# Graph 0's attention products moved directly behind the score groups in TensorE's order

## The chip, the cores and the metric

The kernel runs on all 8 cores of one Trainium2 chip, each core with two of the 16 graphs. The metric is the device time in microseconds (us) of the slowest core, as the median of some runs.

## The reference

For each graph (512 nodes, 384 features) two blocks run one after the other, each on a normalised and clipped input, each added to the residual:

```
h = max(layernorm(x), 0);  x = x + attention(h, adj)      # 12 heads of width 32
h = max(layernorm(x), 0);  x = x + mixing(h, adj)         # 2 layers

attention: q,k,v = h@Wq+bq, h@Wk+bk, h@Wv+bv ; s = q.k/sqrt(32) + beta*adj
           p = softmax(where(adj > 0, s, -9e15)) ; out = p @ v          (per head)
mixing layer: u = h.h^T/sqrt(384); d = softmax(u)*adj; a = d/sum(d)
           ctx = upper(a)@(h Wl+bl) + diag(a)*(h Ws+bs) + lower(a)@(h Wr+br)
           h = relu(layernorm(ctx)*g + b)
```

## The kernel before

Every engine's program is written out by hand and runs in order; semaphores tie the engines together. The attention of a graph is 48 units (12 heads by 4 tiles of 128 nodes). Unit n = 16m + 4t + g is head 4m+g, rows of tile t. The program of each engine is a loop over slots; slot n has on TensorE, in this order: the scores of unit n+2, the pieces whose slot number lies in the first half, the turn of unit n-1, the pieces of the second half.

The steps of a unit in graph 0, with the names used below:

- **group n** (TensorE, L549): scores of units n to n+3, twelve matmuls on strips of 32 rows, issued once in four slots (6, 10, 14, ...) after a wait for mask n-1.
- **mask n** (VectorE, L722): scores out of PSUM with the mask and the row minimum. In VectorE's order it stands in slot n-2.
- **exp n** (ScalarE, L603), in slot n.
- **turn n** (TensorE, L455, four 128x128 transposes into one of two banks), in slot n+1. It waits for exp n and for take n-2.
- **take n** (ScalarE L615, or VectorE L734 for twelve of the units): the turned block out of PSUM, in slot n+2 of that engine.
- **product k** (TensorE, L494, 32 matmuls on strips of 32 columns): units 4k to 4k+3 times v. It waits for take 4k+3. The kind is "pv".
- **copy k** (ScalarE, L673) takes the product; **output turn k** (TensorE, L500, one transpose, kind "ot") waits for it; **division k** (VectorE, L836 and L842) waits for the output turn; GpSimd L1003 adds it to the residual.

Between them stand the pieces that prepare other work: query and key projections of both graphs (kind "qk", TensorE L449, high half by ScalarE L666, low half by VectorE L819) and graph 1's normalised input (kind "h1": three transposes, ScalarE L655, VectorE L813). Units of graph 1 follow from slot 46.

The place of a piece is a table of numbers:

```
put("pv", 0, 7, 10, 15.4, ...)     # product 0 of graph 0 in slot 7, product 1 in slot 10, ...
```

The other engines get the same step later by a fixed number of slots (ScalarE: pv 1.1, qk 0.9, h1 0.8; VectorE: ot 0.1, qk 1.2, h1 0.9). The same numbers give the PSUM banks: up to slot 49 all pieces share two banks in turn (6 and 7), in order of their slots. A piece waits until the piece two places ahead of it in that order has been read:

```
elif before:
    pe.wait_ge(emptied[before[0]], PER[before[0]] * before[1] + before[2] + 1)
```

Of the kernel before, what the change touches and what calls it, by code (L numbers as in the profile page):

```python
# [96 lines left out]
def put(kind, b, *slots, first=0):  # L97

    for k, slot in enumerate(slots):
        SLOTS[kind, b, first + k] = slot  # L100
# [26 lines left out]
put("v", 1, 49.2, 49.4, 51.8, 52.5)  # L127
put("mk", 1, 30.4, 49.1, 49.6, 56.3)
put("qk", 1, 21.3, 23.6, 25.6, 29.4, 37.4, 41.4)
put("pv", 0, 7, 10, 15.4, 18.8, 26.8, 31.6, 34, 38.6, 44.3, 44.3, 46.7, 50.1)  # L130
put("ot", 0, 11.4, 19.2, 20.6, 27.5, 27.6, 36.5, 38.8, 40.3, 46.3, 47.2, 48.9, 53.2)
put("xt", 0, 54, 54.1, 57.3, 57.4, 70.3, 74.9, 75.7, 75.9)
put("pv", 1, 55.4, 59.7, 67.4, 67.4, 74.1, 74.2, 81.3, 88.1, 88.3, 93.5, 97.5, 106)
put("ot", 1, 64.8, 67.7, 70.1, 74.1, 76.6, 81.1, 88.4, 89, 89.2, 95.6, 101.5, 109.6)
# [997 lines left out]
```

## Time and profile before

| | us |
|---|---|
| median of 3 runs | 305.11 (303.61, 305.11, 309.69) |
| span of the profiled execution, slowest core (core 0) | 303.3 |
| spans of the eight cores | 300.8 to 303.3 |
| TensorE busy | 286.0 (94%) |
| VectorE busy | 246.8 (81%) |
| ScalarE busy | 181.3 (60%) |
| GpSimd busy | 143.8 (47%) |

The span runs from the first to the last instruction of a core. The page's chain that ended last is 71% TensorE. Matmuls overlap and their ends are modelled, so the distance from one start to the next says more of TensorE's cost than a busy time does. Graph 0's attention fills about 23 to 103 us of the span; the units of graph 0 are turned between 26 and 93 us.

### The profile page before, as it was taken

The page shows a single profiled execution, that of the slowest core. Times are in us where ns is not written, and L with a number is a line of the kernel's source. Part 1 is how long each engine was busy: PE and PEld are TensorE (multiplying, and loading weights), DVE is VectorE, ACT ScalarE, POOL GpSimd, SP SyncE. Part 2 cuts the span into 40 slices and gives each one's busy share as a digit, 9 for nine tenths or more (in the row PEclk, how much of TensorE's full clock was granted, in tenths as well). Part 3 has the DMA queues.
Part 4 walks back from the last instruction along what each step waited for, and adds up shares of the span by engine and source line. Part 5 has one row for each costly group of instructions (what it writes and reads, how often), then busy time and mean ns, then how long its engine had stood idle before and what let it go on. Part 6 is the DMA issues. An engine that isn't in the chain of part 4 may idle for free.

```text
span 303.3 us, 7264 instructions; the slowest of 8 cores (300.8 to 303.3 us)
## 1 busy us (share of the span) xinstructions
PE 286.0 (94%) x2579; PEld 189.3 (62%) x2579; DVE 246.8 (81%) x686; ACT 181.3 (60%) x433; POOL 143.8 (47%) x190
## 2 busy tenths in 40 slices
PE   6989999999999999999999999999989989999990
PEld 2545657656667766777778676776655656665650
DVE  2769899887879984798989798879786799959796
ACT  1437999899897881769467594965433351216410
POOL 4499870550785575244115014715486023621563
PEclk9999999999999999999999999999999999999997
DMA  6891020148518960050000000030100000000002
GB/s 147 261 319 36 4 78 2 38 120 219 162 43 246 271 171 0 3 138 2 3 0 2 0 3 3 0 140 0 54 27 29 0 2 0 0 3 1 2 0 104
DMA packets 13795, 20.00 MB, mean 66 GB/s; under 512 B 1344, under 2 KB 10816, under 8 KB 13632
## 3 DMA queue, kind: packets, MB, share of 16 engines
q1 hardware_dynamic: 12608, 18.09, 20.2%
q10 hardware_dynamic: 1152, 1.45, 1.8%
q8 instruction: 21, 0.34, 0.5%
q14 instruction: 14, 0.11, 0.1%
HBM read 16.39 MB, written 3.15 MB: 64 GB/s over the span
## 4 chain that ended last, share of the span: by engine, by line
PE 71%; DVE 10%; POOL 10%; DMA 3%; issue 3%; ACT 1%; SPq 1%; DVEq 0%; POOLq 0%
PE ps L449 24%; PE ps L455 18%; PE ps L534 11%; PE ps L494 6%; PE ps L507 6%; PE ps L562 3%; DMA u_sb<-in_weights 3%; POOL hs L970 3%; PE ps L549 2%; POOL maskb L976 2%; POOL ln_rs L944 1%; DVE ln_st L763 1%; PE ps L500 1%; DVE u_sb L852 1%; POOL maskb L973 1%
## 5 line engine op out<-in xcount | busy, mean ns | idle before, releaser
L449 PE MATMUL ps<-w,ht 128*128 128x384 f16 x432 | 75.9, 326 | 0.1
L603 ACT ACTIVATE sp<-sp,neg_max 128x512 f32<-128x512 f32 x96 | 69.2, 722 | 6.3 <-DVE neg_max L722 6.1
L722 DVE CUSTOM_DVE_ANT_0 sp<-ps,maskb 128x512 f32<-128x512 f32 x96 | 64.5, 686 | 8.0 <-PE ps L549 4.7
L615 ACT ACTIVATE pt<-ps 128x512 f32<-128x512 f32 x81 | 47.9, 593 | 18.1 <-PE ps L455 16.7
L449 PEld LDWEIGHTS ps<-w,ht 128*128 128x128 f16 x432 | 42.1, 98 | 25.9 <-DVE ht L813 0.5
L455 PE MATMUL ps<-ident,sp 128*128 128x128 f32 x384 | 57.3, 276 | 0.7 <-issue 0.5
L455 PEld LDWEIGHTS ps<-ident,sp 128*128 128x128 f32 x384 | 44.5, 141 | 13.1 <-issue 6.8
L990 POOL TENSOR_TENSOR h<-hf,h 128x384 f16<-128x384 f32 x32 | 30.0, 949 | 46.3 <-ACT h L678 46.1
L1003 POOL TENSOR_TENSOR x_res<-x_res,o_n 128x128 f32<-128x128 f32 x24 | 11.6, 490 | 50.0 <-DVE o_n L842 49.9
L534 PE MATMUL ps<-h,wt 128*128 128x384 f16 x144 | 26.7, 326 | 0.0
L449 PE MATMUL ps<-h_t,w 128*128 128x512 f16 (+1 forms) x135 | 25.2, 336 | 0.0
L494 PE MATMUL ps<-pt,v_nat 128*32 128x128 f32 x768 | 25.1, 275 | 0.0
L678 ACT ACTIVATE h<-hf 128x384 f16<-128x384 f32 x32 | 16.2, 520 | 12.1 <-DVE hf L891 12.1
L636 ACT ACTIVATE u_sb<-u_sb,u_neg 128x512 f32<-128x512 f32 x16 | 11.4, 715 | 19.9 <-PE ps L455 19.9
L494 PEld LDWEIGHTS ps<-pt,v_nat 128*32 128x32 f32 x768 | 19.8, 109 | 4.8 <-issue 4.2
L944 POOL TENSOR_TENSOR ln_rs<-ln_ve,minus_half 128x1 f32<-128x1 f32 x32 | 20.8, 650 | 2.7
L507 PE MATMUL ps<-ht 128*128 128x512 f16 (+3 forms) x144 | 21.6, 299 | 0.0
L891 DVE SCALAR_TENSOR_TENSOR hf<-ps,row_t 128x384 f32<-128x384 f32 x32 | 17.4, 552 | 4.7 <-PE ps L449 3.2
L852 DVE TENSOR_SCALAR_CACHE_REDUCE u_sb<-ps 128x512 f32<-128x512 f32 x16 | 11.1, 691 | 11.4 <-PE ps L507 6.0
L970 POOL TENSOR_SCALAR hs<-maskb 128x512 f32<-128x512 f32 x7 | 14.6, 2080 | 11.8 <-issue 10.3
L941 POOL TENSOR_SCALAR ln_ve<-ln_mv 128x1 f32<-128x1 f32 x32 | 8.6, 270 | 23.8 <-DVE ln_mv L765 22.9
L534 PEld LDWEIGHTS ps<-h,wt 128*128 128x128 f16 x144 | 14.0, 98 | 8.6
(94 smaller groups left out, 491.2 us busy)
## 6 DMA issues: line engine op xcount, KB each, us to landing
u_sb<-in_weights SPq DMA_DIRECT2D x4, 576.0 KB, 8.8
adj_mix<-in_adj SPq DMA_DIRECT2D x2, 1024.0 KB, 6.3
row_t<-in_rows SPq DMA_DIRECT2D x1, 1920.0 KB, 17.6
adj_mix<-in_weights SPq DMA_DIRECT2D x3, 576.0 KB, 5.7
q_pack<-heads SPq DMA_DIRECT2D x12, 128.0 KB, 3.4
k_pack<-heads SPq DMA_DIRECT2D x12, 128.0 KB, 3.8
out<-x_res SPq DMA_DIRECT2D x8, 192.0 KB, 1.9
maskb<-in_adj SPq DMA_DIRECT2D x4, 256.0 KB, 8.8
```

The source lines that it names most:

```text
L449: last = nc.tensor.matmul(dst, left(c, a), right(c, b), start=(n == 0), stop=(n == len(terms) - 1))
L455: last = nc.tensor.transpose(dst[:, nodes(j)], src(j), ident[:, :])
L494: last = nc.tensor.matmul(dst[HD * g:HD * g + HD, 0:P], v_nat[:, c, P * m + HD * g:P * m + HD * g + HD], pt[:, (UNITS * b + G * k + g) % P ...
L507: last = nc.tensor.matmul(dst[:, P * t:N], ht[:, a, c, nodes(t)], ht[:, bb, c, P * t:N], start=(c == 0 and a == bb), stop=(c == C - 1 and ...
L534: last = nc.tensor.matmul(dst[:, 0:D], lhs, h16[:, side, bb, c, :], start=(n == 0), stop=(n == 3 * len(terms) - 1))
L603: nc.scalar.activation(sp[:, r, :], sp[:, r, :], ACT.Exp, bias=neg_max[:, n:n + 1], scale=-1.0, accum_out=z_att[:, n:n + 1]).then_inc(expe ...
L615: nc.scalar.activation(pt[:, (UNITS * i + n) % PT_RING, :], ps[:, TURN_BANKS[n % 2], :], ACT.Copy).then_inc(pt_ready[0], 1)
L722: nc.vector.tensor_tensor_reduce(sp[:, r, :], ps[:, bank, :], maskb[:, t, :], -SCORE_SCALE, BIG, ALU.add, ALU.min, neg_max[:, n:n + 1]).th ...
L891: nc.vector.scalar_tensor_tensor(out=hf[:, mat, :] if mat < 2 else hs[:, t, :], in0=src[:, 0:D], scalar=1.0 / W_SCALE, in1=row_t[:, b_mix( ...
L944: nc.gpsimd.tensor_tensor(ln_rs[:, norm, t:t + 1], ve, minus_half[:, :], ALU.pow).then_inc(ln_inv[norm], 1)
L970: nc.gpsimd.tensor_scalar(mask_t, maskb[:, t, :], 0.0, MASKED, ALU.is_le, ALU.mult).then_inc(mask_where, 1)
L990: nc.gpsimd.tensor_tensor(h16[:, mat, 1, t, :], hf[:, mat, :], h16[:, mat, 0, t, :], ALU.subtract).then_inc(pr_lo, 1)
```

## The change

Ten of the twelve products of graph 0 get the slot number of a group (6, 10, 14, ...), and so stand directly behind it; their output turns follow two and a half slots behind each. The amount of work is the same.

```
-put("pv", 0, 7, 10, 15.4, 18.8, 26.8, 31.6, 34, 38.6, 44.3, 44.3, 46.7, 50.1)
-put("ot", 0, 11.4, 19.2, 20.6, 27.5, 27.6, 36.5, 38.8, 40.3, 46.3, 47.2, 48.9, 53.2)
+put("pv", 0, 6, 10, 14, 18, 22, 26, 30, 34, 38, 42, 46.7, 50.1)
+put("ot", 0, 8.5, 12.5, 16.5, 20.6, 24.5, 28.5, 32.5, 36.5, 40.3, 44.4, 48.9, 53.2)
```

TensorE's order of the slots concerned (G group, T turn, P product, O output turn, Q query or key projection of graph and number, H input tile of graph 1):

```
slot   before                     after
 6     G8 T5                      G8 P0 T5
 7-9   P0 T6 | T7 Q0.4 | T8       T6 | T7 O0 Q0.4 | T8
10-12  G12 P1 T9|O0 T10|Q0.5 T11 H0   G12 P1 T9|T10|Q0.5 T11 O1 H0
13-15  T12|G16 T13 H1|P2 T14      T12|G16 P2 T13 H1|T14
16-18  T15 H2|H3 T16|G20 T17 P3   T15 O2 H2|H3 T16|G20 P3 T17
19-21  O1 T18|T19 O2|Q1.0 T20     T18|T19 O3|Q1.0 T20
22-25  G24 T21|T22 Q1.1|T23|T24 Q1.2  G24 P4 T21|T22 Q1.1|T23 O4|T24 Q1.2
26-29  G28 T25 P4|T26 O3 O4|T27|Q1.3 T28   G28 P5 T25|T26|T27 O5|Q1.3 T28
30-33  G32 T29|T30 P5|T31|T32     G32 P6 T29|T30|T31 O6|T32
34-37  G36 P6 T33|T34|T35 O5|Q1.4 T36      G36 P7 T33|T34|T35 O7|Q1.4 T36
38-41  G40 T37 P7 O6|T38|O7 T39|Q1.5 T40   G40 P8 T37|T38|O8 T39|Q1.5 T40
42-45  G44 T41|T42|P8 P9 T43|T44  G44 P9 T41|T42|T43 O9|T44
46-47  O8 T45 P10|O9 T46          T45 P10|T46
```

(Graph 1's scores from slot 46 are left out; they stay.) Two products stood directly behind a group already, products 1 and 6. With the order the pairs of the bank ring change too. What some pieces wait for, ahead of taking their bank:

```
piece    before                after
H0       output turn 0         projection Q0.5
H2       H1 (bank 6)           H1 (bank 6)
H3       product 2             output turn 2
O0       projection Q0.4       projection Q0.3
Q1.2     projection Q1.0       projection Q1.1
```

On VectorE the divisions move with the output turns: division 1 stands behind mask 14 and ahead of mask 15 (before: behind mask 21), division 2 between masks 18 and 19, division 6 between masks 34 and 35.

## Rows read from the trace of the kernel before

**Rows 1.** Spans of the cores: core, us, mean granted TensorE clock.

```profile
core 0: 303.3 us, clock 0.994
```

**Rows 2.** Windows of core 0: stretch, length, busy us by engine, clock, DMA.

```profile
26.00:93.00 67.00, 65.47 (x784) 42.88 (x783) 58.07 (x157) 62.86 (x158) 37.81 (x39) 1.00 0.28 77
93.00:216.00 123.00, 122.93 (x1122) 87.43 (x1120) 103.00 (x307) 81.89 (x204) 48.83 (x70) 1.00 0.21 61
```

**Rows 3.** Timeline of TensorE, 38 to 48 us: start, duration, what, idle ahead.

```profile
38.14 0.83 PE L549 MATMUL ps<-qk_split 32*128 32x512 f16 x12 [0.34 <-DVE neg_max L722]
38.89 1.08 PE L494 MATMUL ps<-pt,v_nat 128*32 128x128 f32 x32
39.90 0.66 PE L455 MATMUL ps<-ident,sp 128*128 128x128 f32 x4
40.71 0.33 PE L500 MATMUL ps<-ident,o_t 128*128 128x128 f32 x1 [0.15 <-DVE wt L819]
...
43.26 0.60 PE L455 MATMUL ps<-ident,sp 128*128 128x128 f32 x4
43.69 0.49 PE L455 MATMUL ps<-ident,xn 128*128 128x128 f32 x3
44.02 0.60 PE L455 MATMUL ps<-ident,sp 128*128 128x128 f32 x4
44.55 0.83 PE L549 MATMUL ps<-wt 32*128 32x512 f16 x12
45.31 0.66 PE L455 MATMUL ps<-ident,sp 128*128 128x128 f32 x4
45.80 0.49 PE L455 MATMUL ps<-ident,xn 128*128 128x128 f32 x3
46.23 1.08 PE L494 MATMUL ps<-pt,v_nat 128*32 128x128 f32 x32
```

**Rows 4.** Timeline of TensorE, 71 to 76 us.

```profile
71.31 0.66 PE L455 MATMUL ps<-ident,sp 128*128 128x128 f32 x4
72.21 0.63 PE L455 MATMUL ps<-ident,sp 128*128 128x128 f32 x4 [0.24 <-issue]
...
74.53 1.09 PE L455 MATMUL ps<-ident,sp 128*128 128x128 f32 x8
75.92 0.63 PE L455 MATMUL ps<-ident,sp 128*128 128x128 f32 x4 [0.30 <-issue]
```

**Rows 5.** Timeline of ScalarE, 75 us: take 33.

```profile
75.23 0.60 ACT L615 ACTIVATE pt<-ps 128x512 f32<-128x512 f32 x1 [0.19 <-PE ps L455]
```

**Rows 6.** Timeline of VectorE, 42 to 45 us.

```profile
42.81 0.69 DVE L722 CUSTOM_DVE_ANT_0 sp<-ps,maskb 128x512 f32<-128x512 f32 x1
...
43.42 1.03 DVE L779 TENSOR_SCALAR xn<-x_res,ln_mv,ln_rs 128x384 f32<-128x384 f32 x2
44.37 0.74 DVE L819 SCALAR_TENSOR_TENSOR wt<-ps,col,wt 128x512 f16<-128x512 f32 x1
```

**Rows 7.** Timeline of TensorE and VectorE, 82 us: output turn 6, its division.

```profile
81.63 0.33 PE L500 MATMUL ps<-ident,o_t 128*128 128x128 f32 x1
...
82.10 0.29 DVE L842 TENSOR_TENSOR o_n<-ps,rz_att 128x128 f32<-128x128 f32 x1 [0.44 <-PE ps L500]
82.31 0.68 DVE L722 CUSTOM_DVE_ANT_0 sp<-ps,maskb 128x512 f32<-128x512 f32 x1
```

**Rows 8.** Timeline of TensorE and VectorE: projection Q1.1 and its low half.

```profile
57.38 2.11 PE L449 MATMUL ps<-h_t,w 128*128 128x512 f16 x9
59.32 1.04 PE L455 MATMUL ps<-ident,sp 128*128 128x128 f32 x8
...
60.29 0.75 DVE L819 SCALAR_TENSOR_TENSOR qk_split<-ps,col,qk_split 128x512 f16<-128x512 f32 x1 [0.89 <-ACT qk_split L666]
```

**Rows 9.** Timeline of TensorE and VectorE: group 28 and mask 28 behind it.

```profile
62.23 0.83 PE L549 MATMUL ps<-wt 32*128 32x512 f16 x12
...
63.19 0.69 DVE L722 CUSTOM_DVE_ANT_0 sp<-ps,maskb 128x512 f32<-128x512 f32 x1 [0.94 <-PE ps L549]
```

## The prediction

> **What bounds the kernel now.** I read the cores first: the slowest spans 303.3 us at a mean clock of 0.994 [rows 1], so no throttling enters. The profiled span stands 1.8 us under the median of the three runs, 305.1; I add the change in the span to the median. Then the windows: from 26 to 93 us, where graph 0's units are turned, TensorE is busy 65.5 of 67.0 us, ScalarE 62.9 and VectorE 58.1; from 93 to 216 us TensorE is busy 122.9 of 123.0 us [rows 2]. Two things follow. In the stretch that the change edits three engines are nearly full, and each wait between them is short of cover. And behind it TensorE has no idle time in which a delay could be caught up: what it gains or loses up to 93 us goes through to the end one for one. So the whole question is when TensorE gets to slot 46. The timeline of TensorE, read by starts, gives the price of each piece; those of ScalarE and VectorE give the waits.
>
> **What it saves: switches of the tiling.** A turn takes 0.43 us from start to start (43.26 to 43.69), but 0.53 when a group follows (44.02 to 44.55); the group takes 0.76 (44.55 to 45.31), and the turn behind it 0.49 (45.31 to 45.80). Three transposes of H take 0.33 (43.69 to 44.02) and 0.43 ahead of a product (45.80 to 46.23); a product takes 1.01 (38.89 to 39.90) [rows 3]. So a product away from a group costs about 0.10 going in and 0.06 on the turn behind it. Directly behind a group there is nothing extra: G12 to P1 takes 0.75 (38.14 to 38.89), like a group with a turn behind it, and the 1.01 above is that of this same P1 [rows 3]. Each product that moves there saves 0.10 + 0.06 = 0.16 us. Six do (0, 2, 3, 4, 5, 7); 8 and 9 stood back to back as a pair and save some 0.04 together; 1's and 6's places were direct already. Sum: 1.0 us.
>
> The page TensorEngine Tiling (Array Packing) of the Trainium skill, section Tiling Modes, says that a change of the tiling mode drains the engine. By it a group (strips of rows) followed by a product (strips of columns) is still a change, so one drain of three goes and not two; the rows agree, as G12 to P1 is no shorter than G16 to turn 13.
>
> **What it saves: old waits.** TensorE stalls now at O0, which waits for the low half of Q0.4 in its bank: turn 9 to O0 takes 0.81 where 0.49 is due, 0.32 lost [rows 3]. The order after takes another bank for O0. Turn 31 to turn 32 takes 0.90 (71.31 to 72.21) against 0.49, as product 5 stands late and take 30 waits for the ring of turned blocks that it frees: 0.4 [rows 4]. Its product now comes five slots earlier. All visible idle time of TensorE in the stretch is 67.0 - 65.5 = 1.5 us [rows 2], to which modelled ends may add as much again. I take 1.3 us, with 0.7 and 2.5 as ends.
>
> **The data are there.** Product k directly behind group 4k+8 needs take 4k+3. The group waits for mask 4k+7, and where VectorE takes unit 4k+3 it does so right behind that mask, in under the 0.76 us of the group; where ScalarE takes it the turn lies two turns back. I charge nothing; if a take came late, its cost would be that of one take, 0.6 us [rows 5].
>
> **What it costs, first: H0's bank.** H0 now waits until Q0.5 is read out, and it stands only a turn and an output turn behind Q0.5 on TensorE. Before, Q0.5 started at 41.31 and turn 11 at 43.26; VectorE's low half of it ran from 44.37 to 45.11 [rows 3, 6]. With the starts as they are H0 would wait from 43.8 to 45.1. But division 1 now stands on VectorE behind mask 14, ahead of mask 15 and of the low half. It waits for O1, at about 43.65; from an output turn's start to the division took 0.47 (81.63 to 82.10), and from there to the next mask 0.21 [rows 7]. So mask 15 starts at 43.65 + 0.47 + 0.21 = 44.3 (before 42.81). From mask 15 to the low half were 44.37 - 42.81 = 1.56 us, two normalisations included [rows 6]: it starts at 45.9 and ends at 46.6. H0 goes from 43.75 to 46.65: 2.9 us lost. The bounds are 1.3, if VectorE's order did not count, and 3.3. Everything on TensorE is queued behind it: turn 12, group 16 (which mask 16 awaits), product 2. The earlier slots come out even: division 0 ahead of mask 11 delays G12 by some 0.4, which O0's 0.32 and the switch of product 0 give back.
>
> **Second: H3's bank.** H3 waits for division 2 to read O2, and VectorE reaches it only after mask 18, itself behind H1's low half and take 13, all late by the first stall. Mask 16 starts 0.96 behind its group (62.23 to 63.19) [rows 9]; adding masks at 0.61, take and low half, division 2 comes some 1 us after O2 instead of half a microsecond. Estimate 0.8 us, ends 0 and 1.2.
>
> **Third: Q1.2's bank.** Q1.2 now waits for Q1.1, two turns back, instead of Q1.0. From Q1.1's start to the end of its low half were 60.29 + 0.75 - 57.38 = 3.66 us; its nine matmuls and the two turns end after 60.19 - 57.38, that is 2.8 us (59.32 and two turns of 0.43), and O4 adds 0.1 [rows 8]. So 3.66 - 2.9 = 0.8 us; ends 0.7 and 1.1, as division 4 stands ahead of that low half.
>
> **Fourth: the loop of turn and take.** A turn waits for the take of two turns before, out of the same bank. Where nothing stands between three turns, the loop shows: turn 33 at 74.53, its take at 75.23 for 0.60 with ScalarE idle ahead of it, turn 35 at 75.92 [rows 4, 5]. That is 1.39 us where TensorE needs 0.93, so 0.46 lost. Until now products and output turns stood between the turns and hid it; product 6 was the one place where it stood bare. After the change the bare triples are turns 17 to 19, 25 to 27, 29 to 31, 30 to 32, 37 to 39 (an output turn between), 41 to 43 and 42 to 44; 5 to 7 too, where the rest absorbs it, and 33 to 35, unchanged. That is 6 x 0.46 less 0.1 = 2.6 us. ScalarE, at 94% in this stretch [rows 2], has no room to shorten it; its exps and copies between the takes add to the last loops, and division 6 ahead of mask 35 delays G36: 0.9 us together, an estimate (0 to 2).
>
> **Sum.** -1.0 - 1.3 + 2.9 + 0.8 + 0.8 + 2.6 + 0.9 = +5.7 us. 305.1 + 5.7 = 310.8 us. Behind slot 46 nothing changes but the time.
>
> **Rivals.** A: slower by less than half of it. The waits of the fourth part overlap with those of the first three, since an engine that has been waiting has no backlog: after H0's stall ScalarE is idle and takes at once. If the fourth part comes to its bare 0.46 twice and the second vanishes, the sum is -2.3 + 2.9 + 0.8 + 0.9 = +2.3: 307.4. For it: in rows 3 turns 14 and 15 carried some wait already. Against: the loop of rows 4 and 5 ran with ScalarE idle, and was still 1.39.
> B: faster. The one mechanism is H0's bank: if VectorE reaches the low half of Q0.5 before TensorE wants H0, then 2.9 goes, and masks run ahead so far that parts two and three fall to their lower ends (0 and 0.7) and the loops overlap old waits: -2.3 + 0.7 + 0.9 = -0.7, 304.4. It decides at mask 15: it would have to start before 42.2, that is with division 1 not ahead of it. The order of VectorE speaks against this.
> C: clock. An idle TensorE of 2.9 us at H0 has no like between 26 and 216 us, where the granted clock reads 1.00 [rows 2]. If it fell from 2.4 to 1.2 GHz behind it, the work up to the next group, some 4 us, would take up to twice that: 314.8. The page TensorE: Matmul & The Clock Gate of the Trainium skill, section HAM oscillation, tells of kernels whose waits between bursts put the clock back to half; no row in this stretch shows it.
> D: more stalls than I count, with every upper end of the second to fourth part: +5.7 + 0.4 + 0.3 + 1.1 = +7.5, and the walk through the slots that I made beside the sum, slot by slot, gave 6.6 for slot 46: 312.
>
> **How the numbers follow.** Forecast (4.5 to 6.6) 0.48; A 0.20; B 0.03; C 0.06; D 0.23. The range takes in A's time and D with part of C: 306.3 to 314.5. Two per cent is 6.1 us, about what a measurement of this kernel can tell from no change. Slower by more than that: C, D and the upper fifth of the forecast, 0.06 + 0.23 + 0.12 = 0.41. Faster by 2%: 0.01. Within: 0.58.
>
> **What would show it.** In the timeline of TensorE a stall of near 3 us ahead of H0's three transposes, released by VectorE L819; one ahead of H3 released by L842 and one ahead of Q1.2 by L819; three bare turns at 1.39; groups and products 0.75 apart; product 10, in slot 46, later by 4.5 to 6.6 us; from there to the end the same distances as before. It would be wrong if VectorE were found ahead at H0, if the clock fell, or if the distance behind product 10 changed.

## The result and the profile after

The changed kernel takes 312.94 us (median of 6 runs, 312.04 to 313.73) against 305.25 us of the kernel before on the same chips (6 runs): a ratio of 1.026, 95% interval 1.0226 to 1.0295, slower. Some executions of any of these kernels fall in a slower state with a lower granted clock on one die (one of run 1 below took 353.07 us, at 0.83 on cores 4 to 7), and the ratios, their intervals and the times of the ten kernels in the table below leave them out. The prediction said 310.8 us, with 306.3 to 314.5 as its range. The view of the cores (core, us, mean granted clock) shows more than length:

```profile
core 0: 309.9 us, clock 0.986
core 1: 308.4 us, clock 0.992
core 2: 311.6 us, clock 0.986
core 3: 308.8 us, clock 0.986
core 4: 310.3 us, clock 0.987
core 5: 310.4 us, clock 0.986
core 6: 311.4 us, clock 0.986
core 7: 307.9 us, clock 0.992
```

Before, every core had a clock of 0.991 or more. Now six of eight lie at 0.986 or 0.987, and cores 1 and 7 do not. In all six executions of the changed kernel 32 of the 48 core values lie below 0.990. The windows of core 2, the slowest, place it (columns as in [rows 2]):

```profile
26.50:101.50 75.00, 67.61 (x784) 43.35 (x782) 58.60 (x159) 63.67 (x156) 38.55 (x40) 0.98 0.27 70
101.50:225.00 123.50, 123.43 (x1143) 87.94 (x1145) 102.97 (x307) 82.38 (x205) 48.23 (x70) 1.00 0.21 60
43.00:46.60 3.60, 1.12 (x8) 0.69 (x6) 2.59 (x10) 2.00 (x5) 1.46 (x4) 1.00 0.64 164
46.60:50.00 3.40, 3.38 (x27) 1.93 (x31) 1.00 (x3) 2.38 (x6) 0.00 (x0) 0.50 0.02 5
50.00:53.00 3.00, 2.89 (x49) 2.36 (x41) 2.54 (x7) 1.43 (x5) 0.00 (x0) 1.00 0.00 0
```

TensorE does the same work (its busy time is 2.1 us more, in a stretch 8 us longer), so what was added is waiting, and a piece of work at half clock, 1.2 GHz, right behind the longest wait. From 101.5 us on it is as full as before [rows 2].

TensorE's timeline of core 2, around H0 and H3, answers to [rows 3]:

```profile
43.41 0.60 PE L455 MATMUL ps<-ident,sp 128*128 128x128 f32 x4
43.84 0.27 PE L500 MATMUL ps<-ident,o_t 128*128 128x128 f32 x1
46.62 0.90 PE L455 MATMUL ps<-ident,xn 128*128 128x128 f32 x3 [2.50 <-DVE wt L819]
47.31 1.06 PE L455 MATMUL ps<-ident,sp 128*128 128x128 f32 x4
48.31 1.47 PE L549 MATMUL ps<-wt 32*128 32x512 f16 x12
49.70 1.20 PE L494 MATMUL ps<-pt,v_nat 128*32 128x128 f32 x32
50.83 0.66 PE L455 MATMUL ps<-ident,sp 128*128 128x128 f32 x4
...
52.99 0.55 PE L455 MATMUL ps<-ident,xn 128*128 128x128 f32 x3
54.01 0.55 PE L455 MATMUL ps<-ident,xn 128*128 128x128 f32 x3 [0.47 <-DVE o_n L842]
...
56.69 1.09 PE L455 MATMUL ps<-ident,sp 128*128 128x128 f32 x8
58.08 0.63 PE L455 MATMUL ps<-ident,sp 128*128 128x128 f32 x4 [0.30 <-issue]
...
66.31 0.60 PE L455 MATMUL ps<-ident,sp 128*128 128x128 f32 x4
67.62 2.12 PE L449 MATMUL ps<-h_t,w 128*128 128x512 f16 x9 [0.71 <-DVE qk_split L819]
...
96.62 0.63 PE L455 MATMUL ps<-ident,sp 128*128 128x128 f32 x4 [0.19 <-issue]
97.81 0.63 PE L455 MATMUL ps<-ident,sp 128*128 128x128 f32 x4 [0.56 <-ACT sp L603]
98.28 0.38 PE L562 MATMUL ps<-k_pack,q_pack 128*128 128x512 f16 x1
99.00 0.63 PE L455 MATMUL ps<-ident,sp 128*128 128x128 f32 x4 [0.34 <-issue]
```

Read it from start to start. Output turn 1 stands at 43.84, H0 at 46.62 instead of 0.11 us behind it: 2.7 us lost, released by the low half of Q0.5 (L819). The group behind takes 1.39 us to the product (48.31 to 49.70) where 0.76 is due: the half clock. H2 to H3 takes 1.02 for 0.33, released by the division (L842). Turn 17 (56.69) to turn 19 (58.08) is the bare triple, 1.39 us, as in [rows 4]. Turn 24 to Q1.2 takes 1.31 for 0.44. At the end of the stretch turn 43 to turn 44 takes 1.19 (96.62 to 97.81), released by ScalarE's exp, and the score to turn 45 takes 0.72 for 0.22. VectorE around H0, on the same core:

```profile
44.22 0.29 DVE L842 TENSOR_TENSOR o_n<-ps,rz_att 128x128 f32<-128x128 f32 x1 [1.01 <-PE ps L500]
44.43 0.68 DVE L722 CUSTOM_DVE_ANT_0 sp<-ps,maskb 128x512 f32<-128x512 f32 x1
...
45.04 0.86 DVE L779 TENSOR_SCALAR xn<-x_res,ln_mv,ln_rs 128x384 f32<-128x384 f32 x2
45.82 0.74 DVE L819 SCALAR_TENSOR_TENSOR wt<-ps,col,wt 128x512 f16<-128x512 f32 x1
```

VectorE itself stood idle for 1.01 us ahead of division 1, until output turn 1 was there, and mask 15 and the low half of Q0.5, which H0 waits for, stand behind that.

The whole difference can be laid out by the distance from one group's start to the next, in us (median of the cores; for the changed kernel the cores at full clock, with the others behind a slash; the last column is work that came into or left the stretch: product 4 with its output turn, and at the end one product less and an output turn more; single output turns of 0.11 us that changed their stretch elsewhere are not in it):

| stretch | before | after | difference | of it moved work |
|---|---|---|---|---|
| G8 to G12 | 6.04 | 6.38 | +0.3 | |
| G12 to G16 | 6.42 | 8.77 / 9.4 | +2.4 / +3.0 | |
| G16 to G20 | 5.11 | 5.86 / 6.7 | +0.8 / +1.6 | |
| G20 to G24 | 6.01 | 6.20 | +0.2 | |
| G24 to G28 | 6.54 | 8.54 | +2.0 | +1.1 |
| G28 to G32 | 6.29 | 6.23 | -0.1 | |
| G32 to G36 | 4.25 | 4.98 | +0.7 | |
| G36 to G40, G40 to G44 | 12.49 | 12.58 | +0.1 | |
| G44 to graph 1's first score | 4.59 | 4.81 | +0.2 | -0.9 |
| G8 to graph 1's first V | 61.7 | 68.4 / 69.8 | +6.7 / +8.1 | |

From that V (at 92 to 94 us before, 98 to 103 after) to the last instruction are 208.9 to 209.5 us on all cores of both kernels. What the first part loses, the end shows one for one. On core 4 the clock fell only once group 16 had begun, so its stretches from G12 and G16 are 8.77 and 7.43. The differences, less the moved work, are the waits above and their like, less the switches and old waits that went.

### The profile page after: what moved, and what is told of

It reads as the page before. It is cut to its first block, busy times and chain, and to the rows that moved or that the text cites. A ratio compares the mean times of both kernels' runs of the same rounds, so it can differ in the third digit from the quotient of the medians.

```text
span 311.6 us, 7264 instructions; the slowest of 8 cores (307.9 to 311.6 us)
## 1 busy us (share of the span) xinstructions
PE 288.1 (92%) x2579; PEld 189.8 (61%) x2579; DVE 247.4 (79%) x686; ACT 182.1 (58%) x433; POOL 143.6 (46%) x190
## 4 chain that ended last, share of the span: by engine, by line
PE 68%; DVE 11%; POOL 11%; issue 4%; DMA 3%; ACT 1%; SPq 1%; DVEq 0%; POOLq 0%
PE ps L449 21%; PE ps L455 17%; PE ps L534 10%; PE ps L494 6%; PE ps L507 6%; DMA u_sb<-in_weights 3%; PE ps L562 3%; POOL hs L970 3%; PE ps L549 2%; POOL maskb L976 2%; POOL h L990 1%; DVE u_sb L863 1%; POOL ln_rs L944 1%; DVE u_sb L852 1%; DVE hf L891 1%
## 5 line engine op out<-in xcount | busy, mean ns | idle before, releaser
L603 ACT ACTIVATE sp<-sp,neg_max 128x512 f32<-128x512 f32 x96 | 68.8, 718 | 6.3 <-DVE neg_max L722 6.1
L941 POOL TENSOR_SCALAR ln_ve<-ln_mv 128x1 f32<-128x1 f32 x32 | 8.6, 268 | 26.4 <-DVE ln_mv L765 25.5
```

Source lines behind the costliest of these rows:

```text
L603: nc.scalar.activation(sp[:, r, :], sp[:, r, :], ACT.Exp, bias=neg_max[:, n:n + 1], scale=-1.0, accum_out=z_att[:, n:n + 1]).then_inc(expe ...
```

## The experiments

Ten kernels, each compared with the kernel before on the same chip. The time of the slowest core also carries where its group 4 starts (25.5 to 29 us over the cores of these kernels; why it varies was not examined), so beside the ratio stands the stretch from G8 to the first V, the median of the eight cores: 61.7 before, 69.8 after the change, both as above.

| kernel | us | ratio to before (95%) | G8 to V |
|---|---|---|---|
| the change | 312.94 | 1.026 (1.0226 to 1.0295) | 69.8 |
| 1: output turn 1 behind H0 | 310.59 | 1.0197 (1.0166 to 1.0228) | 66.5 |
| 2: wait filled | 312.01 | 1.0239 (1.022 to 1.0258) | 68.2 |
| 3: products behind a turn | 312.44 | 1.0247 (1.0225 to 1.0269) | 68.5 |
| 4: division 1 behind mask 15 | 312.21 | 1.025 (1.0229 to 1.0271) | 68.6 |
| 5: division 1 behind the low half | 310.72 | 1.0222 (1.0169 to 1.0275) | 67.0 |
| 6: output turn 4 early | 312.57 | 1.0262 (1.0237 to 1.0287) | 68.8 |
| 7: products direct, the rest as before | 306.44 | 1.0064 (1.0043 to 1.0086) | 63.0 |
| 8: all treated | 307.80 | 1.0114 (1.0089 to 1.0139) | 64.3 |
| 9: output turn 2 late | 312.47 | 1.0252 (1.0229 to 1.0276) | 69.3 |
| 10: before with two moves | 304.83 | 1.0005 (0.9978 to 1.0031) | 61.3 |

**1. Output turn 1 behind H0.** In the changed kernel:

```
-put("ot", 0, 8.5, 12.5, 16.5, ...
+put("ot", 0, 8.5, 13.6, 16.5, ...
```

> The changed kernel with output turn 1 in slot 13.6 instead of 12.5: H0 gets bank 7 (behind product 1), output turn 1 gets bank 6 behind Q0.5, and division 1 comes behind the low half of Q0.5 on VectorE. Theory (H0's wait is a bank wait made long by division 1 ahead of mask 15): the wait of 2.77 us ahead of H0 goes, some 0.6 us remains ahead of output turn 1, the clock stays at full rate up to the end, and the time falls by 2.2 + 1.6 = 3.8 us to about 309 us. Rival (VectorE is the bound there and the wait only moves): group 16 starts no more than 1 us earlier and the time falls by under 1 us.

TensorE of core 2:

```profile
42.41 0.49 PE L455 MATMUL ps<-ident,xn 128*128 128x128 f32 x3
42.74 0.60 PE L455 MATMUL ps<-ident,sp 128*128 128x128 f32 x4
43.76 0.33 PE L500 MATMUL ps<-ident,o_t 128*128 128x128 f32 x1 [0.42 <-DVE wt L819]
44.02 0.83 PE L549 MATMUL ps<-wt 32*128 32x512 f16 x12
```

H0's three transposes stand 0.44 behind the turn, without a wait; what is left of the bank's wait is the 0.6 us ahead of output turn 1. G12 to G16 fell from 8.77 to 6.76, G16 to G20 rose by 0.25, no core's clock fell in the stretch. The stretch G8 to V is 3.3 us shorter. The time fell by only some 2 us (ratio 1.026 to 1.0197), where 3.8 was expected. In the profiled run the slowest core, 6, started group 4 at 28.95 us, later than any other core of these kernels; whether such starts account for the whole difference is not shown. The wait did not move on to group 16: the theory holds, the rival of a common bound in VectorE does not. This run changes the bank pair and VectorE's order together; run 5 parts them.

**2. The wait filled with work.** Behind output turn 1:

```
+                if (kind, b, k) == ("ot", 0, 1):
+                    pe.wait_ge(masked, 13)
+                    warm(11)
```

The eleven matmuls write a bank of scores that are already read (hence the wait for mask 12), and the next group writes it anew; nothing of the result depends on them.

> The changed kernel with eleven matmuls of 128x512 that compute nothing needed, behind output turn 1, in a free bank of the scores: 11 x 0.22 = 2.4 us of work inside the wait of 2.77 us. Theory (the idle time of TensorE makes the clock fall to half for 3.4 us, which costs 1.6 us on top of the wait): the granted clock stays at full rate on all cores, H0 starts at the same distance behind output turn 1, and the time falls by about 1.5 us to 311.4. Rival (the low clock lies beside waits on VectorE and costs nothing): the clock stays up and the time is the same within 0.3 us.

TensorE of core 2, and the window that had half clock:

```profile
42.98 0.27 PE L500 MATMUL ps<-ident,o_t 128*128 128x128 f32 x1
43.09 2.54 PE L581 MATMUL ps<-tri 128*128 128x512 f16 x11
45.76 0.55 PE L455 MATMUL ps<-ident,xn 128*128 128x128 f32 x3
46.14 0.60 PE L455 MATMUL ps<-ident,sp 128*128 128x128 f32 x4
46.67 0.83 PE L552 MATMUL ps<-wt 32*128 32x512 f16 x12
```

```profile
46.60:50.00 3.40, 3.29 (x58) 2.28 (x56) 2.57 (x7) 2.83 (x9) 0.00 (x0) 1.00 0.02 5
```

H0 starts 2.78 us behind output turn 1, exactly as late as in the changed kernel, but in none of the eight cores did the clock fall, and groups 12, 16 and 20 lie 8.77 and 5.86 apart on all eight. So the clock is 1.5 us of the change's loss (69.79 less 68.24); the cores of the changed kernel with and without the fall differ by 1.4 (69.8 and 68.4). This is work that computes nothing and shortens the stretch. The time, 312.01, is 0.9 less than the change's, and the intervals of the two ratios overlap, so the gain is shown by the stretch and not by the time alone.

**3. The products behind a turn.**

```
-put("pv", 0, 6, 10, 14, 18, 22, 26, 30, 34, 38, 42, 46.7, 50.1)
+put("pv", 0, 6.5, 10, 14.5, 18.5, 22.5, 26.5, 30.5, 34.5, 38.5, 42.5, 46.7, 50.1)
```

> The changed kernel with nine of the products half a slot later, behind the turn that follows their group (group, turn, product, turn), the bank pairs and output turns as they are. Theory (the loop of turn and take is bare where three turns follow each other, 0.46 us each time, and more from turn 41 on): the gaps of 0.46 ahead of turns 19, 27, 31, 35 and 43 go, 3 to 4 us, while eight switches of the tiling come back at 0.16, 1.3 us: the time falls by 1.5 to 3 us to about 310.5. Rival (switches are what the place is worth, the loop is hidden): the time rises by 1.3 us to 314.

TensorE of core 3, group 20 and what follows: turn 17, product 3, turns 18 and 19 in one line, output turn 3.

```profile
51.91 0.83 PE L549 MATMUL ps<-wt 32*128 32x512 f16 x12
52.67 0.66 PE L455 MATMUL ps<-ident,sp 128*128 128x128 f32 x4
53.25 1.08 PE L494 MATMUL ps<-pt,v_nat 128*32 128x128 f32 x32
54.27 1.09 PE L455 MATMUL ps<-ident,sp 128*128 128x128 f32 x8
55.20 0.27 PE L500 MATMUL ps<-ident,o_t 128*128 128x128 f32 x1
```

Turns 18 and 19 follow without a gap. G20 to G24 fell from 6.20 to 5.87, G32 to G36 from 4.98 to 4.65, G44 on from 4.81 to 4.52: 0.3 each, a loop of 0.46 gone and a switch of 0.16 come back. G28 to G32 gained 0.17 only, and why not 0.3 stays open. G24 to G28, where Q1.1 stands between the turns and no loop was bare, rose by 0.15: the switch alone. At G36 to G40 nothing was gained (6.48), since group 40 waits there for VectorE. The sum is 1.3 us (69.79 to 68.46), a little under the 1.5 to 3 that I expected, and the rival, a stretch longer by 1.3, is out. The time itself, 312.44, is 0.5 less than the change's, which its interval does not tell from nothing.

**4. Division 1 behind mask 15.** VectorE's place of this one step was moved by 0.85 slots; sorted by its old number it came behind mask 15, but still ahead of the normalisations and of the low half, unlike what its expectation says.

```
-            slot += lags.get(kind, 0)
+            slot += lags.get(kind, 0) if (engine, kind, b, k) != ("dve", "ot", 0, 1) else 0.95
```

> The changed kernel with only division 1 moved on VectorE, behind the low half of Q0.5 instead of ahead of mask 15; TensorE's order and the banks are as after the change. Theory (1.3 us of H0's wait is the bank alone, the rest is division 1 ahead of mask 15): H0's wait falls from 2.77 to about 1.3 us, the clock stays at full rate, the time falls by 1.5 + 1.6 = 3.1 us to about 309.8. Rival (it is the bank pair alone): the wait stays near 2.8 us and the time the same.

The idle time ahead of H0 fell from 2.50 to 2.03 us, G12 to G16 to 8.30 at full clock, and the clock fell on four cores (0, 2, 5, 6) instead of six. As a test of its expectation it decides nothing; as it ran it says that mask 15 was a small part (0.5 us), as the division still held back the low half.

**5. Division 1 behind the low half**, the same edit with the sorting number moved too.

> What the fourth run was meant to be: the changed kernel with only division 1 moved on VectorE, now really behind the low half of Q0.5. Theory (part of H0's wait is the bank, part is division 1 in front of that low half): the wait of 2.5 us shown ahead of H0 falls to 1.1 to 1.4, groups 12 to 16 lie 7.5 to 7.8 us apart instead of 8.8 to 9.4, no core's clock falls, and graph 0's part is 2.5 us shorter than on the cores of the changed kernel whose clock fell: about 310.3 us. Rival (the bank alone): 8.3 or more from group 12 to group 16, as in the fourth run, and the time unchanged.

TensorE of core 2:

```profile
42.51 0.27 PE L501 MATMUL ps<-ident,o_t 128*128 128x128 f32 x1
43.86 0.55 PE L456 MATMUL ps<-ident,xn 128*128 128x128 f32 x3 [1.08 <-DVE wt L820]
```

The wait is 1.08 us idle, 1.24 by starts, in place of 2.66; on five of the cores it is 1.23 to 1.24 idle, 1.4 by starts. G12 to G16 takes 7.3 to 7.5, and the clock fell on no core of this execution. (Of the 24 core values of the other three, one lies below 0.990, at 0.985; there is no trace of it.) So the 2.7 us are two things of about equal size: the bank alone costs 1.2 to 1.4 and VectorE's order 1.3 to 1.4. With the clock the moved division is worth 2.8 us of the stretch.

**6. Output turn 4 early**, `24.5` to `23.5`.

> The changed kernel with output turn 4 in slot 23.5 instead of 24.5. It stands ahead of Q1.1, and Q1.2 gets the bank of output turn 4 instead of that of Q1.1. Theory (Q1.2 waits for the low half of Q1.1): the gap of 0.9 us ahead of Q1.2 goes, groups 24 to 28 lie 7.6 to 7.7 us apart instead of 8.54, the time falls by 0.9 to about 312. Rival (VectorE sets the pace there, the wait moves to group 28 or turn 25): the distance stays within 0.2 us.

TensorE of core 5, turns 23 and 24 in one line, then Q1.2:

```profile
62.97 1.04 PE L455 MATMUL ps<-ident,sp 128*128 128x128 f32 x8
63.84 2.11 PE L449 MATMUL ps<-h_t,w 128*128 128x512 f16 x9
```

The gap is gone and G24 to G28 is 7.66, on every core: 0.88 us, what I expected. In the median of the time, where 0.9 was expected too, it hardly shows (312.57); one stretch of all eight cores is the finer measure.

**7. Products direct, the rest as before.** In the kernel before:

```
-put("pv", 0, 7, 10, 15.4, 18.8, 26.8, 31.6, 34, 38.6, 44.3, 44.3, 46.7, 50.1)
+put("pv", 0, 6, 10, 15.4, 18, 26, 30, 34, 38, 42, 44.3, 46.7, 50.1)
```

> The kernel before with seven products directly behind a group (0, 3, 4, 5, 7, 8 new, 1 and 6 as before) and nothing else: output turns, divisions and every bank pair as before. Theory (the loss of the change is in the bank pairs and divisions, and in bare triples of turns; the place itself is worth 0.16 each): 0.8 us of switches gained and some 0.4 at turn 32, against 0.46 each at turns 7, 31 and 32: the time is that of before within 1 us, far from 312. No stall at H0, H3 or Q1.2. Rival (the place behind the group is what costs): slower by 4 us or more, near 310.

TensorE of core 0: product 5, turns 29 and 30, turn 31, turn 32.

```profile
68.29 1.08 PE L494 MATMUL ps<-pt,v_nat 128*32 128x128 f32 x32
69.30 1.09 PE L455 MATMUL ps<-ident,sp 128*128 128x128 f32 x8
70.69 0.63 PE L455 MATMUL ps<-ident,sp 128*128 128x128 f32 x4 [0.30 <-issue]
71.88 0.63 PE L455 MATMUL ps<-ident,sp 128*128 128x128 f32 x4 [0.56 <-ACT sp L603]
```

Eight of the ten products stand directly behind a group here (six new and two old; the "seven" of the expectation miscounts its own list), and the kernel is 0.6% slower, not 2.6%: these places cost 1.3 us in the stretch, the rest of the change, its clock included, five times that. I had expected within 1 us of before, and it is 1.8 us slower. In G32 to G36, longer by 0.66, the fourth turn in a row costs 1.19 us (70.69 to 71.88), since ScalarE then has an exp and a take for each turn and no pause, which the bare 0.46 does not count. G20 to G24 is longer by 0.58 (6.01 to 6.59). There turn 19 starts 1.13 behind turn 18 (50.70), as the copy of product 3 moved on ScalarE from behind take 17 to ahead of it, and that copy waits for output turn 1 (50.59), which stands behind turn 17:

```profile
51.83 0.63 PE L455 MATMUL ps<-ident,sp 128*128 128x128 f32 x4 [0.53 <-issue]
50.96 0.28 ACT L673 ACTIVATE o_t<-ps 128x128 f32<-128x128 f32 x1 [0.30 <-PE ps L500]
```

No run takes this wait out by itself. Where output turns stand between the turns (G28 to G32), the direct place gained 0.17: 6.29 to 6.12.

**8. All treated.**

```
+put("pv", 0, 6.5, 10, 14, 18.5, 22, 26.5, 30.5, 34.5, 38.5, 42.5, 46.7, 50.1)
+put("ot", 0, 8.5, 13.6, 15.7, 20.6, 23.5, 28.5, 33.5, 36.5, 40.3, 44.4, 48.9, 53.2)
```

> The changed kernel with all its waits treated: products directly behind a group only at 1, 2 and 4, where other pieces stand between the turns, and half a slot later elsewhere; output turns 1, 2, 4 and 6 moved to 13.6, 15.7, 23.5 and 33.5 for their banks and divisions. Theory (four separate causes that add): against the unthrottled cores of the changed kernel 2.0 at H0, 0.7 at H3, 0.9 at Q1.2, 1.4 of loops and some 0.3 ahead of group 36, in all 5.3 us, and the throttle's 1.5 with it: 305 to 306.5 us, no more than 0.5% from before. Rival (a common bound, VectorE or ScalarE, in this stretch): the parts do not add, and the time stays above 308.

The stretch went from 68.4 at full clock to 64.3: 4.1 of the 5.3 us. The parts add (G12 to G16 6.76 as in run 1, G24 to G28 7.66 as in run 6, G44 on 4.52 as in run 3) except H3's: G16 to G20 is still 5.73. The time missed its bracket of 305 to 306.5.

**9. Output turn 2 late**, `16.5` to `19.2`, for that missing part.

> The changed kernel with output turn 2 in slot 19.2 (its old place, behind product 3) instead of 16.5. H3 then waits for H1's low half instead of division 2, and division 2 leaves the place ahead of mask 19. The run with all moves had left 5.73 us between groups 16 and 20 with output turn 2 one slot earlier, so the waits there had only moved. Theory (H3's wait is division 2 standing behind mask 18): groups 16 to 20 fall from 5.86 us, on cores at full clock, to 5.1 to 5.3, and the next stretch gains at most 0.15; the time falls by 0.6. Rival (those 0.7 us are the switches and turns 13 to 15 with product 2 ahead of them): 5.7 or more remains.

On the cores at full clock there (0, 5, 7) G16 to G20 fell from 5.86 to 5.15 us, as the theory had it; but G20 to G24 rose by 0.31, twice what I allowed, as product 3 now waits for H2's low half (0.24 us idle) and output turn 2 stands in that stretch. So division 2 was what held H3; a turn one slot earlier, as in run 8, does not free it.

**10. The kernel before with two of the moves**: output turn 0 at 8.5, product 4 at 26.

> The kernel before with two of the moves: output turn 0 in slot 8.5 (it no longer waits for Q0.4's low half, and H0 gets the bank of product 1, read long before) and product 4 directly behind group 28, where output turns stand between the next turns. Theory: 12 to 16 falls from 6.42 us to 6.0, 28 to 32 from 6.29 to 6.12: 0.6 us, 304.1. Rival (division 0 ahead of mask 11 delays group 12 by 0.4): groups 8 to 12 take 6.2 to 6.6 on all cores, and nothing is gained.

G12 to G16 is 5.94 on all cores and G28 to G32 6.12, as expected; G8 to G12 takes 5.98 to 6.61 against 5.81 to 6.23, which is the rival's part. The stretch is 0.4 us shorter, the time the same (ratio 1.0005, 0.9978 to 1.0031). No version clearly faster than before was found.

## Why the prediction was right, and where it was off

The time, 7.7 us longer, lies in the range, but above the forecast's own 4.5 to 6.6 us. It got there through parts of two rivals, the clock of C and the further stalls of D, and one of the prediction's signs of being wrong, that the clock fell, did appear. That the range held is owed to its taking in these two, which had 0.29 of the chances; the forecast proper had 0.48 and missed.

**The bound and the passing on.** Right. TensorE was full behind 101 us as before, and the distance to the end did not change.

**Switches.** Right in size: 0.16 each, by three stretches of run 3, by its G24 to G28 (0.15), and by G28 to G32 of run 10 (0.17). The page TensorEngine Tiling (Array Packing) of the Trainium skill, section Tiling Modes, tells of a drain at each change of mode; the runs agree in that the gain was one switch for each product, with the edge from group to product unchanged at 0.75.

**Old waits.** Oversized. Of the 1.3 us the two named ones come to 0.32 and 0.41. The wait ahead of group 12 (0.34 before, 0.33 after on core 2) and that ahead of group 40 (0.21 in both) stayed.

**Data there.** Right: products start 0.76 behind their group in the changed kernel, or 1.39 with the clock at half.

**H0's bank.** Predicted 2.9 us, measured 2.7, through the chain named: output turn 1, 0.38 us to the division on VectorE, 0.21 to mask 15, 1.39 to the low half. Run 5 parts it as bank 1.2 to 1.4 and division 1.3 to 1.4, against 1.3 and 1.6 in the prediction.

**H3's and Q1.2's banks.** Predicted 0.8 and 0.8, measured 0.7 and 0.9. Runs 9 and 6 took them out, run 9 with 0.3 coming back in the next stretch.

**The loops.** The mechanism held, 0.46 at each bare triple (turns 19, 27, 31), but the term was undersized. The prediction names seven new triples and multiplies by six. Predicted 2.6 + 0.9 us; measured 3 x 0.46, 2 x 0.35 where an output turn stands between, 0.7 at turn 32 and group 36, 0.75 at turn 44 and 0.5 at turn 45, in all 4.0, and a further 0.3 between groups 8 and 12, which I had called even. Run 10, with output turn 0 early, has these 0.3 and more on some cores (G8 to G12 up to 6.61), run 7, with product 0 direct and output turn 0 in its old place, has not (6.09 to 6.19): it is the division, as the prediction named it. Where four turns follow each other ScalarE is the bound, at 1.2 us a unit, as read from turn 44's wait for its exp here and turn 32's in run 7. With the sizes of this section, and the switches at the predicted 1.0, which no run measures as a whole, the sum is -1.0 - 0.7 + 2.7 + 0.7 + 0.9 + 4.0 + 0.3 = 6.9, against the 6.7 measured on the cores at full clock and the 5.7 of the prediction. The walk through the slots that stood beside the sum gave 6.6; it was not worked out in the prediction, so its nearness shows nothing of the terms.

**The clock.** This is the step that failed. I held it at 0.06 that the clock would fall behind H0's wait, and priced it at 4 us. It fell on six of eight cores; run 2, which differs from the change in the filled wait alone, gives 1.5 us. The page TensorE: Matmul & The Clock Gate of the Trainium skill, section HAM oscillation, tells of waits between bursts that put the clock back; the row at 0.50, behind 2.50 us idle, agrees. The 0.06 rested only on no row showing such a fall, and no row had an idle time like the 2.9 us of the forecast either; 32 of 48 core values say how far too low it was. The price was too high: from 46.6 to 50 us TensorE was busy 3.38 us at 1.2 GHz, which at 2.4 GHz is 1.7, and the clock was back before more work came.

So the forecast's number, 310.8, lacked 1.5 for the clock and 1.0 for the loops, groups 8 to 12 and old waits that stayed; 310.8 + 2.5 = 313.3, measured 312.9. Whether the change is slower by over 2%, which I had put at 0.41, turned on these.

## What to carry to other kernels

Where pieces share banks in the order of their slots, moving one piece moves everyone's partner: write out the pairs before and after, and look for a piece whose bank was used one or two pieces ago by something slow to read. Where several engines are nearly full, a step that waits for another engine should not stand ahead of what that engine waits for. A place directly behind another tiled block is worth 0.16 us only if something else still stands between the turns, whose loop costs 0.46 when bare, and if the piece's copy on the next engine does not come ahead of a take that is awaited (run 7).

## What the runs showed of the hardware

TensorE's idle time ahead of H0 went with the clock. In the profiled executions it was 2.50 us idle, and the clock fell to 0.50 on six of eight cores; 2.03 us (run 4), on four of eight; 1.08 to 1.24 us (run 5), on none; 2.50 us filled with 2.4 us of matmuls (run 2), on none. In the changed kernel it fell between H0's start (44.33 on core 3, 46.62 on core 2) and 1.3 us behind it (core 4, at 46.5 with H0 at 45.20), and on core 2 it was back at 1.00 by 50 us. Why it fell on some cores and not on others with the same idle time is not shown. In the profiled executions of runs 1, 3 and 4, cores 4 and 5 had another step much earlier, as core 5 in run 1:

```profile
19.20:25.30 6.10, 6.10 (x37) 2.62 (x36) 3.72 (x6) 1.17 (x2) 5.58 (x5) 0.81 0.53 174
```

That is 0.81 of full clock, ahead of the stretches compared here.
